# TensorE transposes and tile-wise LayerNorm at both ends of a macaron block, and the four FF output products of a round placed together

### Which function is being tuned?

```python
def _layernorm(x, eps=1e-05):            # over the last axis, no gain
    return (x - mean(x)) / sqrt(var(x) + eps)

def ffn(x):                              # M = 64 channels, INNER = 16
    s = einsum('btd,dm->btm', x, Win) + bin_
    h = relu(s[..., None] * W1 + b1)
    g = einsum('btmh,mh->btm', h, W2) + b2
    return einsum('btm,md->btd', g, Wout) + bout

def attn(x):                             # causal linear attention, 16 heads of 32
    q, k, v = split(x @ w_attn)          # q and k through elu + 1
    y = num / (den + 1e-6)               # running sums over the sequence
    return y @ w_proj

x = x + 0.5 * ffn(_layernorm(x))         # x: (16, 1024, 512) float32
x = x + attn(_layernorm(x))
x = x + 0.5 * ffn(_layernorm(x))
```

### What was edited?

At both ends, where an FF runs alone:
- TensorE transposes the normalised tile into PSUM and VectorE (block 0) or ScalarE (blocks 1 and 31) copies it out; before, VectorE transposed 32x32 squares. The FF's input product then contracts over 128 partitions, with a second copy of Win (`win4`), in place of 32 partitions in four row groups.
- LayerNorm's statistics of block 0 (first FF and attention) and of block 31 (last FF) go tile by tile from VectorE to GpSimd, VectorE and ScalarE; before, one small operation served all four tiles after the last.
- The last FF of block 31 is two passes of 128 columns (j = 32: tiles 0 and 1; j = 33: tiles 2 and 3), the first placed among the end of round 31.
- GpSimd and not ScalarE rounds the K part of w_attn; small weights load ahead of w_attn, and the Q and V parts of w_attn no longer wait for the first FF's input product. GpSimd's first LayerNorm row is followed by this copy and its low part, then by the output weights and the bias sums.

In the loop, the FF output product of tile 0 moves behind the last parts of the attention, so that the products of tiles 0 to 3 follow each other; some ScalarE, VectorE and GpSimd operations change places and banks follow.

```diff
+            def flip(half, b, t):
+                o = take(f"f{half}", b, t)
+                e.wait_ge(s_xn[L1 if half else L3], 4 * b + t + 1)
+                e.wait_ge(s_const, 7)
+                for c in range(KC):
+                    op = eng.transpose(o[:, c * P:c * P + P], xhat[t % 2][:, c * P:c * P + P], ident[:, :])
+                op.then_inc(s_flip, 1)
+
+            def ff_in_alone(j):
+                o = take("in", j, 0)
+                half, b = only(j)
+                e.wait_ge(s_win4, 16)
+                for c in range(2 if j < 0 else 1):
+                    e.wait_ge(s_tr[half], 4 * b + tile_of(j, 1, c) + 1)
+                    for k in range(KC):
+                        for n in range(2):
+                            y = xf[0][:, tile_of(j, n, c), 4 * k:4 * k + 4, :].rearrange("p c i -> p (c i)")
+                            op = eng.matmul(o[M * n:M * n + M, P * c:P * c + P], win4[:, k, :], y,
+                                            start=k == 0, stop=k == KC - 1)
+                op.then_inc(s_fi, 1)
...
@@ TensorE, head
-            for part in range(PARTS):
-                ff_in(-2, part)
+            for t in range(TILES):
+                flip(1, 0, t)
+            ff_in_alone(-2)
             for t in range(2):
                 ff_out(-2, t)
...
@@ TensorE, end of a round
                 if on(j):
                     outer(j, 3, 0)
-                if on(j - 1) or on(j + 2):
-                    ff_out(j, 0)
+                if j == NB - 1:
+                    ff_in_alone(NB)
                 if on(j) and updates(j, 3):
                     key(j, 3)
                 if on(j):
                     outer(j, 3, 1)
                 if on(j) and updates(j, 3):
                     update(j, 3)
                 if on(j - 1) or on(j + 2):
+                    ff_out(j, 0)
                     ff_out(j, 1)
                     ff_out(j, 2)
+                if j == NB - 1:
+                    flip(0, j, 2)
+                    flip(0, j, 3)
+                if on(j - 1) or on(j + 2):
                     ff_out(j, 3)
+                if j == NB - 1:
+                    ff_in_alone(NB + 1)
+                    ff_out(NB, 0)
+                    ff_out(NB + 1, 0)
...
@@ GpSimd, head
-            rstds(L1, 0)
+            for t in range(TILES):
+                rstd_of(L1, 0, t)
+            e.wait_ge(s_wa[1], 16)
+            eng.tensor_copy(wa_h[:, :, C:2 * C], wa_st[1][:, :, :]).then_inc(s_wkh, 1)
+            weights_lo(1)
             wout_lo()
             for t in range(TILES):
                 bias(1, 0, t)
-            weights_lo(1)
+                if t == 2:
+                    rstd_of(L2, 0, 0)
+            for t in range(1, TILES):
+                rstd_of(L2, 0, t)
+            weights_lo(0)
             rstds(L1, 1)
-            weights_lo(0)
-            rstds(L2, 0)
-            e.wait_ge(s_nmr[L2], 1)
+            e.wait_ge(s_nmr[L1], TILES + 1)
             weights_lo(2)
             weights_lo("p")
...
@@ VectorE, head
+            for t in (0, 2):
+                for k in (t, t + 1):
+                    stats(L1, 0, k)
+                    var_of(L1, 0, k)
+                for k in (t, t + 1):
+                    shift_of(L1, 0, k)
             for t in range(TILES):
-                stats(L1, 0, t)
-            shift(L1, 0)
-            for t in range(TILES):
-                transposed(1, 0, t)
-            for t in range(TILES):
-                stats(L1, 1, t)
+                flipped(1, 0, t)
             for i in range(INNER):
                 hidden(-2, i)
             sums(-2)
-            shift(L1, 1)
+            stats(L1, 1, 0)
             for t in range(TILES):
                 ff_out(1, 0, t)
                 stats_of_sum(L2, 0, t)
-            shift(L2, 0)
+                if t:
+                    shift_of(L2, 0, t - 1)
+                var_of(L2, 0, t)
+            shift_of(L2, 0, 3)
...
@@ VectorE, end of round 31 (hidden(NB, ..) stands between the last outer sums)
+                    hidden(NB + 1, 0)
...
+                    hidden(NB + 1, 15)
+                    sums(NB + 1)
+                    ff_out(0, NB - 1, 0)
+                    ff_out(0, NB - 1, 1)
+                    ff_out(0, NB - 1, 2)
+                    ff_out(0, NB - 1, 3)
```

More of the change, by code:

```diff
@@ L139, in alone, with tile_of, lone, nth_flip @@
         def alone(j):
-            return j < 0 or j == NB
+            return j < 0 or j >= NB
         def only(j):
-            return (0, NB - 1) if j == NB else (1, j + 2)
+            return (0, NB - 1) if j >= NB else (1, j + 2)
+        def tile_of(j, n, c):
+            return 2 * (c if j < 0 else j - NB) + n
+        def lone(half, b):
+            return b < 2 if half else b == NB - 1
+        def nth_flip(half, b, t):
+            return (4 * b if half else 8) + t + 1
+        def by_tile(n, b):
+            return b == NB - 1 if n == L3 else b == 0
+        def nth_row(n, b, t):
+            return b + (t + 1 if by_tile(n, b) else 1) + (3 if n != L3 and b > 0 else 0)
         def halves(j):
@@ L210, in give @@
             for kind, b, i in products:
-                there = on(b) and not (kind in ("o0", "o1") and (kind, b, i) in spot) and not (kind in ("up", "key") and not updates(b, i))
+                there = (on(b) or kind == "in") and not (kind in ("o0", "o1") and (kind, b, i) in spot) and not (kind in ("up", "key") and not updates(b, i))
                 if there:
@@ L383, in bias @@
                 n = L1 if half else L3
-                e.wait_ge(s_xn[n], 4 * b + TILES)
+                e.wait_ge(s_xn[n], 4 * b + (t + 1 if n == L3 and b == NB - 1 else TILES))
                 e.wait_ge(s_hbout, 1)
@@ L460, in _ @@
                 if on(j + 2):
+                    bias(1, j + 2, 3)
                     rstds(L2, j + 2)
+                if j == NB - 1:
+                    bias(0, NB - 1, 0)
+                    bias(0, NB - 1, 1)
+                    rstd_of(L3, j, 2)
+                    rstd_of(L3, j, 3)
+                    bias(0, NB - 1, 2)
+                    bias(0, NB - 1, 3)
         @block.scalar
@@ L472, in normalise @@
             def normalise(n, b, t):
-                e.wait_ge(s_nmr[n], b + 1)
-                if t >= 2:
+                e.wait_ge(s_nmr[n], nth_row(n, b, t))
+                if t >= 2 and n != L2 and lone(n == L1, b):
+                    e.wait_ge(s_flip, nth_flip(n == L1, b, t - 2))
+                elif t >= 2:
                     e.wait_ge({L1: s_tr[1], L2: s_xT, L3: s_tr[0]}[n], 4 * b + t - 1)
@@ L502, in ff_bias @@
                 w = columns(j)
+                if alone(j):
+                    eng.activation(ffs[p, w], bank[spot["in", j, 0][0]][p, 0:w.stop - w.start],
+                                   ACT.Identity, bias=binc[p, 0:1]).then_inc(s_fs, 1)
+                    return
                 eng.activation(ffs[p, w].rearrange("p (t r i) -> p r t i", r=4, i=D),
@@ L589, in _ @@
             copy(wa_h[:, :, 0:C], wa_st[0][:, :, :], s_whi)
+            for t in range(TILES):
+                normalise(L2, 0, t)
+                if t > 0:
+                    channels(0, t - 1)
+            channels(0, 3)
             e.wait_ge(s_wa[2], 16)
             copy(wa_h[:, :, 2 * C:], wa_st[2][:, :, :], s_whi)
[L592 to L599, removed]
             e.wait_ge(s_wp, 64)
             copy(wp_h[:, :, :], wp_st, s_whi)
-            for j in range(NB + 2):
+            for j in range(NB):
                 if j == 0:
@@ L624, in _ @@
                 if j == 0:
-                    hidden(-1, 2)
+                    hidden(-1, 0)
                 if on(j + 2):
@@ L628, in _ @@
                 if j == 0:
-                    hidden(-1, 3)
+                    hidden(-1, 1)
                 if on(j):
@@ L632, in _ @@
                 if j == 0:
+                    hidden(-1, 2)
+                    hidden(-1, 3)
                     hidden(-1, 4)
                     hidden(-1, 5)
-                    hidden(-1, 6)
-                    hidden(-1, 7)
                 if on(j):
@@ L639, in _ @@
                 if j == 0:
-                    hidden(-1, 8)
-                    hidden(-1, 9)
+                    hidden(-1, 6)
                 if on(j):
@@ L644, in _ @@
                 if j == 0:
-                    hidden(-1, 10)
-                    hidden(-1, 11)
+                    hidden(-1, 7)
+                    hidden(-1, 8)
                 if on(j):
@@ L649, in _ @@
                 if j == 0:
+                    hidden(-1, 9)
+                    hidden(-1, 10)
+                    hidden(-1, 11)
                     hidden(-1, 12)
+                if on(j):
+                    key(j, 0)
+                if j == 0:
                     hidden(-1, 13)
                     hidden(-1, 14)
[L653 to L656, removed]
                     hidden(-1, 15)
                     sums(-1)
+                if on(j):
+                    values(j, 0)
```

(174 more changed lines are left out.)

345 lines of the change are left out of this document (203 added, 142 removed).

### Where does the old version spend its time?

The page is one execution under the profiler, slowest core; times in us unless marked ns, Lnnn a source line. Parts: engine busy times, 40 slices in busy tenths (PEclk is TensorE's granted clock), DMA queues, the critical chain, the costliest instruction groups (busy, mean ns, idle before and its releaser), DMA issues.

```text
span 2337.3 us, 75313 instructions
## 1 busy us (share of the span) xinstructions
PE 2261.3 (97%) x32834; PEld 1762.8 (75%) x32834; DVE 1903.3 (81%) x3363; ACT 1432.7 (61%) x2285; POOL 841.7 (36%) x864
## 2 busy tenths in 40 slices
PE   3999999999999999999999999999999999999995
PEld 2777777777777777777777777777777777777774
DVE  5878888888888888888888888888888888887766
ACT  5765656655656565656665656665656665656554
POOL 5333333333333333333333333333333333333322
PEclk7999999999999999999999999999999999999997
DMA  6001101221111111111211111111111211111111
GB/s 176 21 20 38 56 23 55 56 56 38 56 25 53 56 56 38 56 28 50 57 56 38 56 29 48 57 56 38 56 28 49 57 56 38 56 29 31 38 38 38
DMA packets 49660, 111.57 MB, mean 48 GB/s; under 512 B 8241, under 2 KB 10289, under 8 KB 45234
## 3 DMA queue, kind: packets, MB, share of 16 engines
q1 hardware_dynamic: 49330, 106.74, 15.8%
HBM read 72.12 MB, written 34.60 MB: 46 GB/s over the span
## 4 chain that ended last, share of the span: by engine, by line
PE 94%; DVE 3%; ACT 1%; issue 1%; POOL 0%; DMA 0%; DVEq 0%; SPq 0%; POOLq 0%; ACTq 0%
PE bank L1133 39%; PE att L1133 23%; PE att L1239 6%; PE att L1160 6%; PE att L1264 6%; PE att L1181 3%; PE bank L1190 3%; PE att L1255 2%; PE bank L1227 2%; PE bank L1181 1%; PE bank L1207 1%; PE bank L1275 1%; DVE acc_psum L794 1%; PE att L1227 1%; PE att L1150 1%
## 5 line engine op out<-in xcount | busy, mean ns | idle before, releaser
L495 ACT ACTIVATE xhat<-res,nmr,rstd 128x512 f32<-128x512 f32 x384 | 298.3, 809 | 323.8 <-DVE nmr L764 289.1
L512 ACT ACTIVATE ffr<-ffs,b1c,w1c 128x512 f32<-128x512 f32 (+2 forms) x560 | 433.7, 795 | 21.6 <-DVE acc_psum L794 18.8
L398 POOL TENSOR_SCALAR_AFFINE_SELECT A<-A 128x512 f32<-128x512 f32 x256 | 158.4, 637 | 733.2 <-ACT A L470 733.2
L794 DVE SCALAR_TENSOR_TENSOR acc_psum<-ffr,w2c,acc_psum 128x512 f32<-128x512 f32 (+2 forms) x525 | 382.3, 728 | 38.3 <-ACT ffr L512 16.9
L387 POOL TENSOR_TENSOR res<-res,hbout 128x512 f32<-128x512 f32 x256 | 324.6, 1291 | 3.4 <-ACT xhat L495 3.4
L394 POOL TENSOR_TENSOR A<-qT,A 128x512 f32<-128x512 f32 x128 | 218.6, 1708 | 290.2 <-DVE qT L823 153.7
L756 DVE BATCH_NORM_STATS2 st<-res 128x6 f32<-128x512 f32 x384 | 260.4, 678 | 12.5 <-DMA res<-in_L_attn_x_dram 7.9
L1133 PE MATMUL att<-xh,wa_h 128*128 128x512 f32 x644 | 258.5, 401 | 2.1 <-DVE xl L773 1.5
L1133 PE MATMUL att<-xl,wa_h 128*128 128x512 f32 x644 | 254.9, 396 | 0.0
L1133 PE MATMUL att<-xh,wa_l 128*128 128x512 f32 x644 | 254.8, 396 | 0.0
L1133 PE MATMUL bank<-wa_h,xh 128*128 128x512 f32 x512 | 217.9, 426 | 0.0
(11 more groups left out here) (120 smaller groups left out, 5109.7 us busy)
## 6 DMA issues: line engine op xcount, KB each, us to landing
xf<-scratch SPq DMA_DIRECT2D x128, 256.0 KB, 4.5
res<-in_L_attn_x_dram SPq DMA_DIRECT2D x31, 1024.0 KB, 5.6
out_dram<-res SPq DMA_DIRECT2D x31, 1024.0 KB, 4.3
scratch<-rden SPq DMA_DIRECT2D x128, 8.0 KB, 1.6
res<-in_L_attn_x_dram SPq DMA_DIRECT2D x4, 256.0 KB, 4.3
kT<-in_L_attn_w_attn_dram SPq DMA_DIRECT2D x1, 1024.0 KB, 5.7
qT<-in_L_attn_w_attn_dram SPq DMA_DIRECT2D x1, 1024.0 KB, 5.8
v<-in_L_attn_w_attn_dram SPq DMA_DIRECT2D x1, 1024.0 KB, 8.1
```

The costliest lines, as they stand in the source:

```text
L398: eng.affine_select(out=A[:, h, :, :], in_=A[:, h, :, :], compare_op=ALU.is_ge, fill=0.0, base=0, pattern=[[0, 4], [1, P]], channel_multip ...
L495: eng.activation(xhat[t % 2][:, :], res[b % SLOTS][:, t, :], ACT.Identity, bias=nmr[:, n, b % 2, t:t + 1], scale=rstd[:, n, b % 2, t:t + 1 ...
L512: eng.activation(ffr[i % 2][p, w], ffs[p, w], ACT.Relu, bias=b1c[p, i:i + 1], scale=w1c[p, i:i + 1]).then_inc(s_hr, 1)
L794: eng.scalar_tensor_tensor(psum[p, w], r[p, w], w2c[p, i:i + 1], psum[p, w], ALU.mult, ALU.add).then_inc(s_hm, 1)
```

### How fast was the old version?

| | before |
|---|---|
| median of 3 runs | 2338.08 us (2337.89 to 2339.19) |
| the profiled execution, its time / its span | 2339.05 us / 2337.3 us |
| TensorE busy (share of the span) | 2261.3 us (97%) |
| VectorE / ScalarE / GpSimd busy | 1903.3 (81%) / 1432.7 (61%) / 841.7 us (36%) |
| 0 to 50 us: TensorE / VectorE busy | 13.83 / 28.32 us |
| 145 to 2200 us: TensorE busy | 2047.62 of 2055 us |
| 2300 to 2337.3 us: TensorE / VectorE busy | 12.06 / 18.14 us |
| granted TensorE clock 20 to 50 us / 145 to 2300 us / 2310 to 2330 us | 0.50 to 0.59 / 1.00 / 0.50 |

### What was predicted before the run?

The prediction took TensorE to bound the loop, with a serial path at the head and tail. From 2338 us it took 12 for the rounds, 7 for the head and 9 for the tail: 2310 us, 8 times in 10 within 2302 to 2323.

### Did it help?

Change in run time: -0.41%.

| | before | changed |
|---|---|---|
| median of 5 runs | 2337.89 us (2336.47 to 2339.19) | 2328.53 us (2325.0 to 2329.52) |
| ratio to before | | 0.9959, 95% interval 0.9946 to 0.9973 |
| span of the profiled execution | 2337.3 us | 2327.3 us |
| TensorE / VectorE busy | 2261.3 / 1903.3 us | 2266.8 / 1935.2 us |

The kernel became 9.4 us faster, outside the predicted 2302 to 2323 us; a third of the forecast 28 us came.

The account below looks back on a forecast made before the run.

Parts of the forecast that it names:

- The tail: Behind the last attention sum: two tiles instead of four go the serial way, 15.0 to about 7 us; 9 us off.
- The rounds: In the loop: one entry and one exit between product kinds go, 0.38 us a round, about 12 us in 32 rounds.
- only TensorE's own time counts: In the loop: TensorE stands in the chain almost without gaps; what ScalarE and VectorE swap is hidden, no cost taken.
- The saving of a change between kinds of product: On TensorE each round: switching between output projection and FF products costs 0.19 us on entry and exit; 0.38 us saved.
- The way to the other side, the banks: In each round TensorE might wait for two VectorE operations of 0.70 us: 45 us back, 2355 us; chance of slower 0.04.
- The head: Before the first projection: hidden channels some 5 us sooner, LayerNorm saves some 3, GpSimd gives about 1 back; 7 us off.

### Why was the prediction wrong?

The main cause of the measured 9.4 us is the tail. With the tail changed alone, everything else as before, the kernel took 2329.97 us against 2339.02 us, 9.0 us less, and that is nearly the whole gain. The prediction also took 12 us from the rounds and 7 us from the head; both came out near zero (in the traces 0.3 us in rounds 4 to 29 and 0.7 us up to them), each because what TensorE gained was given back.

**The tail: right in sum, its parts less so.** Said: 9 us, since two tiles instead of four go the serial way behind the last attention sum, and that way falls from 15.0 to about 7 us. Shown: 9.0 us by that run. The trace of the changed kernel has where: 15.0 us fell to 8.9 us between that sum and the hidden channels, 1.9 us less of a gain than said, and 20.2 to 17.6 us from there to the end made up for it. The prediction named what is given back and what is saved at the very end without sizing either, so that the sum came out at 9 us is in part luck. Which move of the tail brings how much wasn't isolated.

**The rounds: the failed step is that only TensorE's own time counts and that the moves on the other engines are hidden.** The prediction named ScalarE's and VectorE's moves and left out GpSimd's altogether. GpSimd had got two bias sums between its products of q and the key sum. With GpSimd's order in the rounds put back and all else changed, the kernel took 2321.75 us, 6.8 us less than the 2328.53 us of the change, and TensorE's 32 denominator products, which wait for GpSimd's products, took 1.01 us in place of 1.20 to 1.29 us (once 1.61). So GpSimd's order ate 6.8 us of what the new rounds bring; in the traces, which lie 8.1 us apart, 3.9 us of it fell ahead of the scores of round 4 and 3.8 us in rounds 4 to 29.

**The saving of a change between kinds of product: right in kind, too large in size, and not free.** Said: 0.38 us in each round, since the FF output products and the output projection each cost 0.19 us more behind the other kind and one such change on either side goes. Starts of TensorE's groups, averaged over rounds 4 to 29, give in us:

| stretch | before | changed | GpSimd's order back |
|---|---|---|---|
| even round, last output projection products to the next round | 7.14 | 6.91 | 6.91 |
| odd round, the same stretch | 6.38 | 6.44 | 6.43 |
| even round, value products of tile 2 to the key transposes | 4.51 | 4.30 | 4.30 |
| denominator products, even + odd | 2.02 | 2.50 | 2.02 |
| pair of rounds | 140.12 | 140.10 | 139.81 |

An even round saves 0.23 us in this stretch, not 0.38. Part of the rest is the last tile's six FF products, 0.82 us in place of 0.70 in every round. By its semaphore the first of them waits for a bank that VectorE's add of the first tile's product frees; in the even round near 1110 us that add ended 0.25 us before this product began. That this wait makes the 0.12 us is likely, not shown. An odd round saves nothing: TensorE's first FF product there waits 0.3 us for VectorE's low part of the hidden sums. The 0.21 us of the third row the prediction didn't see. It comes from the order on the other engines, which the prediction called hidden; which operation brings it wasn't isolated.

**The way to the other side, the banks: real, but far smaller than priced.** Said: two waits of 0.70 us in each round, 45 us. With the grouping made alone on the kernel before, TensorE waited 0.3 us in an odd round and 0.2 us in an even one for banks that VectorE frees; the stretch of the table's first two rows grew by 0.21 and 0.14 us in place of shrinking by 0.38, and the kernel took 2342.0 us, 3 us more than before. The changed kernel avoids most of this by VectorE's order: with the low part of the hidden sums put back ahead of an attention sum, on top of GpSimd's old order, the same waits appeared and 2321.75 us became 2330.11 us, no better than with the tail alone. So the grouping pays only with VectorE's new order beside it.

**The head: the size at the first projection was right, the step beyond it was missing.** Said: 7 us off, carried to the end. The first projection came 8.2 us sooner in the traces (41.25 against 49.41 us; kernels with the old head began it at 47.2 to 49.4 us, those with the new one, where nothing held it back, at 41.3 to 42.0 us). But round 0 changed too, and took 122.9 us from its first projection to the scores of round 1 in place of 117.1 us: 5.8 us of the 8.2. The trace has where. The last denominator products wait 2.06 us for GpSimd, whose product waits for VectorE's last part of q. The scores of the second tile wait 3.06 us for VectorE's low part of y. And TensorE's clock fell to 0.5 of full speed for two stretches of 3.4 us, at 78.4 and at 102.3 us, where in the kernel before it stayed at full speed from 52.5 us to the tail. With the whole change except for rounds 1 to 30 the kernel took 2331.34 us, no less than with the tail alone, and its scores of round 4 began at 374.91 us, against 374.58 us with the tail alone. That an earlier start is worth nothing because the other engines aren't ready is refuted: with the first projection held to 48.75 us the changed kernel took 2336.4 us, 7.9 us more. Its trace was 4.8 us behind at round 4 and 6.3 us at the end, so a part of this arose in rounds that had the same order, and why is open. What in round 0 costs how much was read from the traces, not isolated.

### What carries over to other kernels?

When the bound engine stands in its chain without gaps, the others may still be only a few tenths of a microsecond behind it. Then a reordering is costed engine by engine, and the queue that nobody looked at (here GpSimd at 36% busy) is followed up to the instruction that the bound engine waits for. A saving at the head is followed through the first rounds, not up to the first product, and a serial tail, where little else runs, gave nearly all that was forecast for it.

### What did the runs show of the hardware that was not expected?

Where a running sum of VectorE and an addition or product of GpSimd overlap, the one that began later takes longer. Such meetings in the changed kernel, by the timelines of GpSimd and VectorE (L449 is a product of q and the key sum, L442 a bias sum, L1000 a running sum):

```profile
1058.76 1.30 POOL L449 TENSOR_TENSOR A<-qT,A 128x512 f32<-128x512 f32 x1 [6.31 <-DVE zc L1005]
1059.13 2.00 DVE L1000 TENSOR_TENSOR_SCAN A<-kT 128x512 f32<-128x512 f32 x1
1060.01 2.22 POOL L442 TENSOR_TENSOR res<-res,hbout 128x512 f32<-128x512 f32 x1
1061.06 0.66 DVE L989 SCALAR_TENSOR_TENSOR kT<-att,kT 128x512 f32<-128x512 f32 x1
...
1061.75 1.57 DVE L1000 TENSOR_TENSOR_SCAN A<-kT 128x512 f32<-128x512 f32 x1
1062.19 2.22 POOL L442 TENSOR_TENSOR res<-res,hbout 128x512 f32<-128x512 f32 x1
```

Each running sum and bias sum here began while the other engine's operation was under way, and each took longer than the 1.2 to 1.3 us it takes alone. In the kernel before, VectorE mostly came first, and then it kept its time:

```profile
1059.33 1.23 DVE L834 TENSOR_TENSOR_SCAN A<-kT 128x512 f32<-128x512 f32 x1
1059.53 2.13 POOL L394 TENSOR_TENSOR A<-qT,A 128x512 f32<-128x512 f32 x1 [5.29 <-DVE zc L839]
```

The traces of the kernel before, of the changed one and of the one with GpSimd's old order have 307 such meetings of over 0.1 us, 142 of them in the changed kernel. In every one the later operation ended 1.07 to 1.12 us after the earlier one, as if it had stood still until then. In the changed kernel the later running sums took 1.84 us in the median and those that met none 1.26 us; GpSimd's later products took 2.14 against 1.29 us, its later bias sums 2.22 against 1.29 us. The earlier one of a meeting kept its time (1.26, 1.30 and 1.30 us in the median). The bias sums are not the only cause: with GpSimd's old order 33 running sums still took 1.85 us in the median beside its products, among them one of 2.00 us in the same place as the first above. All of the changed kernel's bias sums and running sums by the table of groups (count, busy us, mean ns, idle us before):

```profile
L442 POOL TENSOR_TENSOR res<-res,hbout 128x512 f32<-128x512 f32 x256 | 353.9, 1403 | 0.4 <-ACT xhat L567 0.4
...
L1000 DVE TENSOR_TENSOR_SCAN A<-kT,zc 128x512 f32<-128x512 f32 x64 | 102.3, 1598 | 0.6
```

The same table with GpSimd's order put back:

```profile
L442 POOL TENSOR_TENSOR res<-res,hbout 128x512 f32<-128x512 f32 x256 | 326.6, 1298 | 0.4 <-ACT xhat L569 0.4
...
L1002 DVE TENSOR_TENSOR_SCAN A<-kT,zc 128x512 f32<-128x512 f32 x64 | 89.6, 1400 | 0.6
```

In the kernel before, these took 1291 and 1286 ns. The sum that reads PSUM (L989) keeps its 0.66 us beside the same GpSimd work. By the Trainium skill, "SBUF — State Buffer", section "Who interferes with whom", a VectorE instruction with two SBUF inputs contends with a GpSimd instruction that reads SBUF. The running sum has both inputs in SBUF, and the bias sum and the product read SBUF; the trace agrees, with 1.84 against 1.26 us, 2.22 against 1.29 us and 2.14 against 1.29 us.

The granted clock fell in round 0 of the changed kernel, for 3.4 us each time, 1.5 us after an idle stretch of TensorE of 2.06 us that ended at 76.84 us, and 1.3 us after one of 3.06 us that ended at 100.97 us. The four other kernels with the new head have both stretches too, of 2.05 to 2.06 and 3.06 to 3.07 us: the longer one went with a fall in all of them, the shorter one in only two. In the kernel before, an idle stretch of 2.47 us that began at 96.2 us was followed by no fall. At the lower level (1.2 GHz) the six products at 102.7 us took 2.84 us, and 1.58 us in the kernel before at the higher (2.4 GHz): 1.3 us that no wait in the trace shows.
